# Biases folded into the weights behind a layer norm, and weights prepared in the first step

## The chip, the core and the metric

The kernel runs on one NeuronCore of a Trainium2 chip. The core has a matrix engine (PE), a vector engine (DVE), a scalar engine (ACT), a general one (POOL) and a queue engine (SP) that issues DMAs; each works through its own list in order, and semaphores tie the lists together. The time is the device time of one execution, in microseconds. Before the change it is 2097.22 us, the median of three runs (2095.16 to 2101.71).

## What is computed

64 graphs of 256 nodes with 256 features each go through two layers of a graph convolution and a mixture of experts, in fp32.

```python
x = x + _L0_gnn_ref(_layernorm(x), adj, L0_gnn_W, L0_gnn_b)             # relu(A_norm @ (xn @ W.T + b))
x = x + _L0_ffn_ref(_layernorm(x), sW1, sb1, ..., eW1, eb1, ..., gW, gb)  # shared MLP + 2 of 4 experts, gates softmax(xn @ gW + gb)
x = x + _L1_gnn_ref(_layernorm(x), adj, nodemask, L1_gnn_W, L1_gnn_b)
x = x + _L1_ffn_ref(_layernorm(x), router_w, w1, b1, w2, b2)             # 2 of 8 experts per node
```

The layer norm has neither gain nor offset, so every row of `xn` sums to zero. Five linear maps read such a row and add a bias: the two graph convolutions (`g0`, `g1`), the shared MLP's first layer (`sW1`, `sb1`), the first layer of the four experts (`eW1`, `eb1`) and the gate (`gW`, `gb`).

## The kernel before

The first part, the graph stage, goes over 32 pairs of graphs (512 rows) in a pipeline of four stages; the second part sorts the rows by expert and does the last mixture in units of 256 rows. The change touches the graph stage and what runs ahead of it.

`over_steps` runs 35 steps: four written out, six turns of a loop over four steps, and the rest written out. In one step four pairs are in work: pair a in layer 0's graph convolution, b in layer 0's mixture, c in layer 1's graph convolution, d in the router of layer 1; the next pair is brought in at the end. Each engine has a function `step` of its own in which the order of its work is written out by hand.

Products are made of three single-pass matmuls (`mm3`, L1221 to L1225): each fp32 operand is split into a high part in fp32r (`...h`) and the remainder (`...l`), and high x high, low x high and high x low are summed in PSUM. ACT makes the high part from PSUM (`high`, L465), DVE the low part by subtracting the high part from the bank (`low`, L686), and only then the bank is free again. The weights are split in the same way (`w0h`, `w0l`, out of `stage`).

A linear map of pair a or c (`linear`, L1238) starts each 256-column product with a matmul of ones against a bias row (L1248); `brow` holds the bias in row 0 and the low part in row 32. The layers S1 (shared, two products), E1 (experts, four) and S2 (one) go through `dense` (L1270) and start with a matmul of the bias against 512 ones (L1275). So a step has eight bias matmuls of 256 columns, in T0 (pair a) and T1 (pair c), and seven of 512. The gate's bias is added by DVE in `choices` (L754).

The order on PE in a step, as far as it matters: T0 for the first graph, transposes of `xnB` and of the payload, T0 for the second graph, the gate product GL (L1334), S1 twice, the router RL (L1345), the convolution M0, transposes of `xnY`, E1 twice, S2, T1, E1, the first expert product EP0, E1, the positions (L1367), half of the convolution M1, the transposes of the combine weights `cb` (L1380), the other half, EP1, G (L1390), the transposes of the next rows, the output product O1 (L1403), the transposes of the next adjacency.

DVE makes the low parts (L691, L693, L700), the statistics of four layer norms per step (L706 to L715), the gate and router choices (`choices`, L754 to L866, with `oh2` on L800 and `cb` on L833), and the gating (L951, L955). POOL takes the power -0.5 for each norm (`power`, L1135), adds the residuals in two halves (L1145) and sends pair rows to their experts by eight indirect DMAs per pair (L1160, from the fifth step on). ACT makes the norms (L495) and the high parts, and scales by the degrees (L475, L488).

Ahead of the first step: SP issues the weight loads, waits for all of them, issues sixteen fillers to spare rows of the tables `routed` (L388) and stores the split biases of the last mixture (`bias_parts`, L392). ACT loads the bias rows in twenty DMAs, makes the degrees, waits for all weights, makes the high part of all weights in four pieces (L634) and waits for `bias_parts` (`mb_kept`) before its first step. DVE splits all biases and makes the low part of the weights (L1004 to L1027). PE waits for `w_ready` of seven before its first step.

Of the kernel before, what the change touches and what calls it, by code (L numbers as in the profile page):

```python
# [8 lines left out]
fp32 = mybir.dt.float32  # L9
# [79 lines left out]
B0 = {"g0": 0, "g1": D, "sb1": 2 * D, "eb1": 3 * D, "sb2": 3 * D + E0 * EH1}  # L89
B0_COLS = 3 * D + E0 * EH1 + P  # L90
LOW_ROW = 32

def build(nc, a, out):
# [5 lines left out]
    with ctx:  # L99
# [14 lines left out]
        brow = keep("brow", [P, B0_COLS], f32r)  # L114
# [3 lines left out]
        gb = keep("gb", [P, E0])  # L118
# [17 lines left out]
        btmp = keep("btmp", [P, B0_COLS], f32r, stage_stack)  # L136
# [82 lines left out]
        bias_loaded, o_copied = sem("bias_loaded"), sem("o_copied")  # L219
# [50 lines left out]
        def w0(half, name, lo, cols):  # L270
            c0, _ = W0[name]
            return (w0h, w0l)[half][:, c0 + lo:c0 + lo + cols]

# [81 lines left out]
        def _(sp):  # L355
# [5 lines left out]
            sp.dma_start(k2(col("g0"), KD), kp(a["g0W"])).then_inc(w_loaded, 16)  # L361
            sp.dma_start(k2(col("g1"), KD), kp(a["g1W"])).then_inc(w_loaded, 16)
            sp.dma_start(k2(col("sW1"), KD), kp(a["sW1"])).then_inc(w_loaded, 16)
# [3 lines left out]
            sp.dma_start(k2(col("gW"), KD), kp(a["gW"])).then_inc(w_loaded, 16)  # L367
            for e in range(E0):
                sp.dma_start(k2(col("eW1")[:, e * D:(e + 1) * D], KD), kp(a["eW1"][e])).then_inc(w_loaded, 16)
                c0 = e * P + (e % 2) * EH2  # L370
                if e == 0:
                    sp.wait_ge(w_ready, 1)
                sp.dma_start(col("eW2")[:, c0:c0 + EH2], a["eW2"][e]).then_inc(w_loaded, 16)
# [16 lines left out]
            sp.wait_ge(mb_steps, 1)  # L390
            for i, part in enumerate((mb_hi, mb_lo)):
                sp.dma_start(bias_parts[i], part[:, :].bitcast(fp32)).then_inc(mb_kept, 16)  # L392
# [11 lines left out]
            def step(k):  # L404
# [10 lines left out]
                if starts(k):  # L415
# [3 lines left out]
                    load(nxt)  # L419

# [37 lines left out]
        def _(act):  # L458
# [10 lines left out]

            def high_scaled(job, n, dst, gph, d):  # L470
# [33 lines left out]

            def lead_rows(n):

                for i in range(KD):
                    high(f"xT0k{i}", n, xThA[:, i, :])
# [17 lines left out]
            def step(k):  # L526
# [11 lines left out]
                if B:  # L538
                    for i in range(KD):
                        high(f"xT1k{i}", b, xThB[:, i, :])  # L540
# [21 lines left out]
                if A:  # L562
                    for q in range(2):
                        conv_out(f"M0g{q}", a, xnA, q, dsc[slot(a)][:, 0, :])
                if C_:
                    for i in range(KD):
                        high(f"xT2k{i}", c, xThY[:, i, :])
# [33 lines left out]
                if A:  # L601
                    norm(a, "1", x[slot(a)], xnB)
# [10 lines left out]
            act.wait_ge(w_ready, 2)  # L613
            for row in (0, LOW_ROW):
                for name, src in (("g0", a["g0b"]), ("g1", a["g1b"]), ("sb1", a["sb1"]), ("eb1", a["eb1"]), ("sb2", a["sb2"])):
                    flat = src if len(src.shape) == 1 else src.rearrange("e n -> (e n)")
                    n = flat.shape[0]
                    act.dma_start(bstage[row:row + 1, B0[name]:B0[name] + n], flat.rearrange("(a n) -> a n", a=1)).then_inc(bias_loaded, 16)
# [6 lines left out]
            act.dma_start(gb[:, :], a["gb"].rearrange("(a n) -> a n", a=1).to_broadcast([P, E0])).then_inc(bias_loaded, 16)  # L625
# [5 lines left out]
            act.wait_ge(w_loaded, 16 * 16)  # L631
# [891 lines left out]
```

## Time and profile before

| what | before |
|---|---|
| median of three runs | 2097.22 us |
| the profiled execution | 2095.54 us, span 2093.7 us |
| graph stage, start to about | 1450 us |
| PE busy (share of the span) | 1947.6 us (93%) |
| DVE, ACT, POOL busy | 1365.5 (65%), 1255.5 (60%), 958.1 (46%) us |
| mean granted clock of PE | 0.978 |

The span goes from the first to the last instruction of the program. Busy times are sums over an engine's instructions, without those that only wait or issue. Matmuls are pipelined and their ends are modelled, so that PE's busy share says little about how near it is to its bound. The view in order of time gives for each instruction its start, its length, and in brackets the idle time of its engine before it, with the instruction that ended the wait.

### The profile page before, as it was taken

How to read it: one execution, taken by the hardware profiler on the slowest of the kernel's cores; microseconds unless marked ns; L12 is line 12 of the kernel's file. 1: busy time of each engine (PE TensorE's matmuls, PEld its weight loads, DVE VectorE, ACT ScalarE, POOL GpSimd, SP SyncE). 2: the span in 40 equal slices, each digit the busy share in tenths (PEclk: the TensorE clock that was granted, in tenths of full speed). 3: DMA queues.
4: the chain of work that ended last, by engine and by line, in shares of the span. 5: the costliest groups of instructions: out<-in, count | busy, mean ns of one | idle time of the engine just before them, and what ended most of it. 6: DMA issues, size and time to landing. Idle time of an engine off the chain costs nothing. (4 is left out here: it accounts for less than half of the span.)

```text
span 2093.7 us, 47169 instructions
## 1 busy us (share of the span) xinstructions
PE 1947.6 (93%) x14401; PEld 1818.4 (87%) x14402; DVE 1365.5 (65%) x4566; ACT 1255.5 (60%) x2743; POOL 958.1 (46%) x926
## 2 busy tenths in 40 slices
PE   2899999999999999999999999996599999999997
PEld 2798898898898888888889889985599999999997
DVE  5567876778777777778777787766655555433332
ACT  3566666666665666666666666644355556555554
POOL 2124344444344343444444444534244444677776
PEclk9899999999999999999999999996699999999999
DMA  5101111111111111111111111103443334677775
GB/s 151 31 21 42 42 46 63 57 42 42 58 59 50 43 42 62 58 47 42 52 58 57 42 42 52 37 26 121 114 122 121 119 118 138 120 123 122 120 120 70
DMA packets 125429, 151.43 MB, mean 72 GB/s; under 512 B 18009, under 2 KB 112799, under 8 KB 125218
## 3 DMA queue, kind: packets, MB, share of 16 engines
q1 hardware_dynamic: 84932, 79.95, 13.8%
q0 software_dynamic: 38720, 67.82, 13.6%
q8 instruction: 105, 1.72, 0.4%
q10 hardware_dynamic: 1568, 1.09, 0.2%
q14 instruction: 104, 0.85, 0.1%
HBM read 76.72 MB, written 74.17 MB: 72 GB/s over the span
## 5 line engine op out<-in xcount | busy, mean ns | idle before, releaser
L1135 POOL TENSOR_TENSOR rs<-vp,minus_half 128x4 f32<-128x4 f32 (+1 forms) x128 | 170.8, 1334 | 678.0 <-DVE vp L715 574.2
L1160 POOL DMA_INDIRECT routed<-pay,idx x248 | 242.4, 977 | 88.3 <-issue 88.3
L1195 POOL DMA_INDIRECT out<-ysb,isel x136 | 211.0, 1551 | 81.7 <-DVEq L1105 44.6
L1088 DVE TENSOR_TENSOR hTl<-bank,hTh 128x512 fp32r<-128x512 f32 x136 | 94.1, 692 | 198.7 <-ACT hTh L652 198.7
L1192 POOL DMA_INDIRECT out<-ysb,isel x136 | 133.9, 984 | 183.4 <-DVE ysb L1098 158.4
L652 ACT ACTIVATE hTh<-bank 128x512 fp32r<-128x512 f32 x136 | 81.3, 597 | 211.6 <-PE bank L1426 209.7
L693 DVE SCALAR_TENSOR_TENSOR hl<-bank,hh 128x512 fp32r<-128x512 f32 x192 | 128.0, 679 | 121.2 <-ACT hh L468 121.0
L1444 PE MATMUL bank<-b1r,ones_r 128*128 x544 | 179.8, 330 | 4.8 <-DVE hTl L1088 1.7
L706 DVE BATCH_NORM_STATS2 st<-x 128x6 f32<-128x256 f32 x512 | 177.5, 408 | 2.9 <-DMA x<-in_x 1.7
L1083 DVE TENSOR_TENSOR gTl<-bank,gTh 128x512 fp32r<-128x512 f32 x136 | 94.1, 692 | 123.0 <-ACT gTh L642 121.6
L1224 PE MATMUL bank<-w1l,gTh 128*128 x544 | 154.8, 285 | 0.0
L1223 PE MATMUL bank<-w1h,gTh 128*128 x544 | 154.6, 284 | 0.0
L1225 PE MATMUL bank<-w1h,gTl 128*128 x544 | 154.5, 284 | 0.0
L1224 PE MATMUL bank<-w1l,hTh 128*128 x544 | 153.7, 283 | 0.0
L1223 PE MATMUL bank<-w1h,hTh 128*128 x544 | 153.5, 282 | 0.0
L1225 PE MATMUL bank<-w1h,hTl 128*128 x544 | 153.4, 282 | 0.0
L468 ACT ACTIVATE hh<-bank 128x512 fp32r<-128x512 f32 x192 | 111.2, 594 | 67.8 <-PE bank L1225 67.6
L1223 PE MATMUL bank<-xThB,w0h 128*128 128x512 f32 x384 | 151.5, 395 | 0.0
L1224 PE MATMUL bank<-xTlB,w0h 128*128 128x512 f32 x384 | 151.4, 394 | 0.0
L1225 PE MATMUL bank<-xThB,w0l 128*128 128x512 f32 x384 | 151.1, 393 | 0.0
L1444 PEld LDWEIGHTS bank<-b1r,ones_r 128*128 128x128 f32 x544 | 104.0, 191 | 12.2 <-issue 11.2
L1145 POOL TENSOR_TENSOR x<-x,xnA 128x512 f32<-128x512 f32 x64 | 81.5, 1299 | 64.3 <-ACT xnA L488 63.7
(256 smaller groups left out, 7012.5 us busy)
## 6 DMA issues: line engine op xcount, KB each, us to landing
g<-routed SPq DMA_DIRECT2D x272, 130.5 KB, 2.4
adj<-in_adj SPq DMA_DIRECT2D x31, 512.0 KB, 4.7
x<-in_x SPq DMA_DIRECT2D x31, 512.0 KB, 4.0
out<-ysb,isel POOLq DMA_INDIRECT x272, 3.3
routed<-cst SPq DMA_DIRECT2D x32, 130.5 KB
routed<-pay,idx POOLq DMA_INDIRECT x256, 4.9
w1l<-in_w SPq DMA_DIRECT2D x16, 256.0 KB, 5.8
adj<-in_adj ACTq DMA_DIRECT2D x1, 512.0 KB, 5.2
```

What stands on the lines that cost most here:

```text
L468: nc.scalar.activation(dst, ps[BANK[job]][:, :], func).then_inc(hi_done[BANK[job]], 1)
L693: ins = V.scalar_tensor_tensor(out=dst, in0=bank[:, :], scalar=0.0, in1=hi, op0=op, op1=ALU.subtract)
L706: ins = V.bn_stats(st[q][:, t, :], src[:, t, :])
L1083: V.tensor_tensor(gTl[v][:, :], ps[v][:, :], gTh[v][:, :].bitcast(fp32), ALU.subtract).then_inc(gT_lo, 1)
L1135: G.tensor_tensor(rs[q][:, 0:cols], vp[q][:, 0:cols], minus_half[:, 0:cols], ALU.pow).then_inc(pow_ready[q], 1)
L1160: G.indirect_dma_start(out=routed[i], out_offset=bass.IndirectOffsetOnAxis(ap=idx[s][:, i, t:t + 1], axis=0), in_=pay[s][:, t, :], in_offs ...
L1192: G.indirect_dma_start(out=out, out_offset=at, in_=ysb[q][:, i, :], in_offset=None, bounds_check=TOK - 1, oob_is_err=False).then_inc(retur ...
L1195: G.indirect_dma_start(out=out, out_offset=at, in_=ysb[q][:, i, :], in_offset=None, bounds_check=TOK - 1, oob_is_err=False, compute_op=ALU ...
L1223: mm(o, left[0], right[0], start=start, stop=False)
L1224: mm(o, left[0], right[1], start=False, stop=False)
L1225: return mm(o, left[1], right[0], start=False, stop=stop)
L1444: mm(o, ones_r[:, 0:P], b1r[:, bass.ds(e * D + w * E1 * D, D)], start=True, stop=False)
```

## The change

Because a normed row sums to zero, one can be added to each of its elements: `(xn + 1) @ W'` with `W' = W + c`, where `c = (b - column sum of W) / 256` is one number per column, equals `xn @ W + b`. The rows are lifted by one where their transposes are split (`high_lifted`, `low_lifted`), in all three places where a pair's rows are split in the graph stage. The five biases are folded into `stage` on chip: PE forms bias minus column sum in fp32 (`column_sums`), DVE adds it to the weights (`fold`), and the split into high and low parts follows in four pieces (`split_high`, `split_low`). The bias matmuls of T0, T1, S1 and E1 and the gate's bias go away; S2, whose input is no normed row, keeps its own.

Only the first weight (`g0`) is folded and split ahead of the first step. The others follow in step 0: two column sums on PE behind T0, three high parts on ACT behind the convolution's output, and on DVE two folds, the other biases, three low parts and the gate's packing. PE waits for `w_ready` of three in step 0 and of seven in step 1; ACT waits for `w_ready` of seven and for `bias_parts` in step 0 ahead of the norm of the first pair. On SP the weights come in another order, the loads of the second pair follow them at once, `bias_parts` is stored in step 0, and the fillers are issued in step 1. ACT issues sixteen loads in place of twenty.

```diff
+LIFT = 1.0
+        W0_SPLIT = (0, KD * D, W0["sW2"][0] - E0 * KD * EH1, W0["sW2"][0], W0_COLS)
+        def fold_places(i):
+            return ([("g0", ps[4][:, 0:D])], [("g1", ps[5][:, 0:D]), ("sW1", ps[5][:, D:2 * D]), ("gW", ps[7][:, 0:E0])], [("eW1", ps[6][:, :])])[i]
...
@@ SP
-            sp.wait_ge(w_loaded, 16 * 16)
-            sp.wait_ge(misc, 16)
-            for r in range(2):
-                for e in range(E1):
-                    sp.dma_start(routed[r][E1 * CAP + e * P:E1 * CAP + (e + 1) * P, :], fillers).then_inc(padded, 16)
...
+                if k[1] == 0 and k[2] == 0:
+                    keep_biases()
+                if k[1] == 0 and k[2] == 1:
+                    spare_rows()
@@ ACT
+            def high_lifted(job, n, dst):
+                full(job, n)
+                nc.scalar.activation(dst, ps[BANK[job]][:, :], ACT.Copy, bias=LIFT).then_inc(hi_done[BANK[job]], 1)
+            def split_high(i):
+                lo, hi = W0_SPLIT[i:i + 2]
+                if i < 3:
+                    act.wait_ge(folded, i + 1)
+                else:
+                    act.wait_ge(w_loaded, 8 * 16)
+                nc.scalar.activation(w0h[:, lo:hi], stage[:, lo:hi], ACT.Copy).then_inc(w_hi, 1)
...
                     norm(a, "0", x[0], xnA)
+                    split_high(0)
...
                         conv_out(f"M0g{q}", a, xnA, q, dsc[slot(a)][:, 0, :])
+                    if k[1] == 0 and k[2] == 0:
+                        for i in range(1, 4):
+                            split_high(i)
...
+                    if k[1] == 0 and k[2] == 0:
+                        act.wait_ge(w_ready, 7)
+                        act.wait_ge(mb_kept, 2 * 16)
                     norm(a, "1", x[slot(a)], xnB)
...
-            act.wait_ge(w_loaded, 16 * 16)
-            for i in range(4):
-                cols = slice(i * W0_COLS // 4, (i + 1) * W0_COLS // 4)
-                nc.scalar.activation(w0h[:, cols], stage[:, cols], ACT.Copy).then_inc(w_hi, 1)
-            act.wait_ge(mb_kept, 2 * 16)
             over_steps(act, step)
@@ DVE
+            def low_lifted(job, n, dst, hi):
+                dve.wait_ge(hi_done[BANK[job]], val(n, HI_USES[BANK[job]], HI_USE[job]))
+                V.scalar_tensor_tensor(out=dst, in0=ps[BANK[job]][:, :], scalar=LIFT, in1=hi, op0=ALU.add, op1=ALU.subtract)\
+                    .then_inc(bank_free[BANK[job]], 1)
...
-                    after(V.tensor_tensor(ch["lg"][:, 0:T, 0:E0], gates[:, :, 0:E0], gb[:, :].unsqueeze(1).to_broadcast([P, T, E0]), ALU.add))
+                    after(V.tensor_copy(ch["lg"][:, 0:T, 0:E0], gates[:, :, 0:E0]))
...
+            def fold(i):
+                dve.wait_ge(fold_sum, i + 1)
+                for ins in [V.scalar_tensor_tensor(out=w, in0=sums, scalar=1.0 / (LIFT * D), in1=w, op0=ALU.mult, op1=ALU.add)
+                            for w, sums in fold_views(i)]:
+                    pass
+                ins.then_inc(folded, 1)
...
+                if k[1] == 0 and k[2] == 0:
+                    for i in range(1, 3):
+                        fold(i)
+                    other_biases()
+                    for i in range(1, 4):
+                        split_low(i)
+                    gate_weights()
                 if A:
                     dve.wait_ge(x1_ready, val(a, 2, 2))
                     stats(a, "1", x[slot(a)])
@@ PE
-                        mm(o, ones_r[:, 0:P], brow[:, B0[bias]:B0[bias] + D], start=True, stop=False)
...
-                dense(n, f"E1e{i}", e_blocks, [(xThB[:, k, :], xTlB[:, k, :]) for k in range(KD)], B0["eb1"] + i * EH1)
+                dense(n, f"E1e{i}", e_blocks, [(xThB[:, k, :], xTlB[:, k, :]) for k in range(KD)], None)
+            def column_sums(i):
+                pe.wait_ge(fold_in[i], 16 * (1, 3, 4)[i])
+                sums = fold_products(i)
+                for o, bias, parts in sums:
+                    mm(o, ones_r[:, 0:P].bitcast(fp32), bias, start=True, stop=False)
+                    for k, part in enumerate(parts):
+                        ins = mm(o, minus_ones[:, :], part, start=False, stop=k == KD - 1)
+                ins.then_inc(fold_sum, 1)
...
-                    linear(a, "T0", "xT0", xThA, xTlA, "g0", "g0", (1,))
+                    linear(a, "T0", "xT0", xThA, xTlA, "g0", (1,))
+                if k[1] == 0 and k[2] == 0:
+                    column_sums(1)
+                    column_sums(2)
```

## Rows read from the trace of the kernel before

**Rows 1.** Stretches: length; busy time and instructions by engine, granted clock, DMA share, GB/s.

```profile
17.00:27.70 10.70, 0.00 (x0) 0.00 (x0) 10.48 (x18) 3.40 (x4) 0.00 (x0) 1.00 0.84 205
32.60:59.50 26.90, 15.90 (x84) 13.79 (x84) 13.04 (x39) 13.42 (x32) 6.11 (x6) 0.84 0.14 40
...
200.00:600.00 400.00, 389.55 (x2754) 356.33 (x2753) 305.09 (x1140) 258.93 (x590) 176.51 (x186) 1.00 0.15 50
```

**Rows 2.** Groups of TensorE: line, tiles, shapes, count | busy us, mean ns | idle before, releaser.

```profile
L1275 PE MATMUL bank<-ones_r,brow 128*128 128x512 f32 x224 | 93.7, 418 | 0.0
...
L1248 PE MATMUL bank<-brow,ones_r 128*128 128x256 f32 x256 | 76.8, 300 | 11.9 <-issue 8.2 <-DVE ATl L691 2.0 <-DVE xTlY L691 1.7
```

**Rows 3.** PE in order of time, one step: start us, us, what [idle before <-releaser].

```profile
648.90 0.39 PE L1403 MATMUL bank<-o_bias,cbT 128*128 128x256 f32 x1 [0.66 <-DVE hl L955]
...
659.19 0.27 PE L1334 MATMUL bank<-gWp,xThB 128*128 128x8 f32 x1
...
662.69 0.39 PE L1275 MATMUL bank<-ones_r,brow 128*128 128x512 f32 x1
662.92 0.39 PE L1223 MATMUL bank<-xThB,w0h 128*128 128x512 f32 x1
...
684.81 0.60 PE L1380 MATMUL bank<-cst,cb 128*16 128x128 f32 x4
...
691.23 0.39 PE L1403 MATMUL bank<-o_bias,cbT 128*128 128x256 f32 x1 [0.72 <-DVE hl L955]
```

**Rows 4.** DVE in order of time in the same step.

```profile
657.06 0.88 DVE L700 SCALAR_TENSOR_TENSOR TlA<-bank,dsc,ThA 128x256 fp32r<-128x256 f32 x2 [1.81 <-ACT ThA L475]
657.85 1.28 DVE L691 TENSOR_TENSOR xTlB<-bank,xThB 128x512 fp32r<-128x512 f32 x2
...
665.24 1.29 DVE L693 SCALAR_TENSOR_TENSOR hl<-bank,hh 128x512 fp32r<-128x512 f32 x2 [3.21 <-ACT hh L468]
...
670.54 0.69 DVE L691 TENSOR_TENSOR xTlY<-bank,xThY 128x512 fp32r<-128x512 f32 x1 [1.76 <-ACT xThY L468]
...
672.39 0.23 DVE L791 TENSOR_TENSOR ch_r<-ch_r,cst 128x64 f32<-128x64 f32 x1
...
674.55 1.18 DVE L800 TENSOR_TENSOR ch_oh<-ch_r,cs_b 128x64 f32<-128x64 f32 x1
...
684.46 0.17 DVE L833 TENSOR_TENSOR cb<-ch_c,cb 128x16 fp32r<-128x16 f32 x1
```

**Rows 5.** POOL, and last ACT, in order of time in the same step.

```profile
661.33 1.01 POOL L1135 TENSOR_TENSOR rs<-vp,minus_half 128x4 f32<-128x4 f32 x1 [7.20 <-DVE vp L715]
...
672.10 0.96 POOL L1160 DMA_INDIRECT routed<-pay,idx  x1 [0.30 <-issue]
673.09 2.55 POOL L1145 TENSOR_TENSOR x<-x,xnA 128x512 f32<-128x512 f32 x2
...
662.65 2.08 ACT L495 ACTIVATE xnY<-x,rs 128x256 f32<-128x256 f32 x4 [0.82 <-POOL rs L1137]
```

**Rows 6.** DVE and POOL in order of time, in a late and in the second step.

```profile
1146.49 3.33 DVE L791 TENSOR_TENSOR ch_r<-ch_r,cst 128x64 f32<-128x64 f32 x1
...
75.09 1.15 DVE L789 TENSOR_TENSOR ch_r<-ch_r,cs_m 128x64 f32<-128x64 f32 x1
...
1146.18 0.96 POOL L1160 DMA_INDIRECT routed<-pay,idx  x1 [0.31 <-issue]
...
74.87 2.54 POOL L1145 TENSOR_TENSOR x<-x,xnA 128x512 f32<-128x512 f32 x2 [22.16 <-ACT xnA L488]
```

**Rows 7.** ACT and PE in order of time, at the start.

```profile
30.51 2.07 ACT L495 ACTIVATE xnA<-x,rs 128x256 f32<-128x256 f32 x4 [10.11 <-DMA bias_parts<-mb_lo]
...
59.55 0.55 PE L1248 MATMUL bank<-brow,ones_r 128*128 128x256 f32 x1 [1.35 <-DVE ATl L691]
```

**Rows 8.** DVE in order of time, second step and last steps.

```profile
86.34 0.69 DVE L693 SCALAR_TENSOR_TENSOR hl<-bank,hh 128x512 fp32r<-128x512 f32 x1 [1.46 <-ACT hh L468]
...
1372.16 0.69 DVE L693 SCALAR_TENSOR_TENSOR hl<-bank,hh 128x512 fp32r<-128x512 f32 x1 [1.98 <-ACT hh L468]
```

More of the change, by code:

```diff
@@ L218, in build @@
         mb_kept = sem("mb_kept")
-        bias_loaded, o_copied = sem("bias_loaded"), sem("o_copied")
+        bias_loaded, rows_in = sem("bias_loaded"), sem("bias_rows_in")
+        fold_in = [sem(f"fold_in{i}") for i in range(3)]
+        fold_sum, folded = sem("fold_sum"), sem("folded")
         misc = sem("setup_steps")
@@ L383, in _, with spare_rows, keep_biases @@
             fillers = cst[:, C_PAD:C_PAD + ROW]
-            sp.wait_ge(w_loaded, 16 * 16)
-            sp.wait_ge(misc, 16)
-            for r in range(2):
-                for e in range(E1):
-                    sp.dma_start(routed[r][E1 * CAP + e * P:E1 * CAP + (e + 1) * P, :], fillers).then_inc(padded, 16)
-            sp.wait_ge(mb_steps, 1)
-            for i, part in enumerate((mb_hi, mb_lo)):
-                sp.dma_start(bias_parts[i], part[:, :].bitcast(fp32)).then_inc(mb_kept, 16)
+            def spare_rows():
+                sp.wait_ge(misc, 16)
+                for r in range(2):
+                    for e in range(E1):
+                        sp.dma_start(routed[r][E1 * CAP + e * P:E1 * CAP + (e + 1) * P, :], fillers).then_inc(padded, 16)
+            def keep_biases():
+                sp.wait_ge(mb_steps, 1)
+                for i, part in enumerate((mb_hi, mb_lo)):
+                    sp.dma_start(bias_parts[i], part[:, :].bitcast(fp32)).then_inc(mb_kept, 16)
             def load_experts():
@@ L613, in _ @@
             act.wait_ge(w_ready, 2)
+            row_of = lambda src: (src if len(src.shape) == 1 else src.rearrange("e n -> (e n)")).rearrange("(a n) -> a n", a=1)
+            for name, src in (("g0", a["g0b"]), ("g1", a["g1b"]), ("sb1", a["sb1"]), ("gb", a["gb"]), ("eb1", a["eb1"])):
+                flat = row_of(src)
+                act.dma_start(bstage[0:1, B0[name]:B0[name] + flat.shape[1]], flat).then_inc(rows_in, 16)
             for row in (0, LOW_ROW):
[L615 to L618, printed above, removed]
+                act.dma_start(bstage[row:row + 1, FOLDED:FOLDED + P], row_of(a["sb2"])).then_inc(bias_loaded, 16)
             for r0 in (0, 4, 8):
@@ L872, in lead_rows, with gate_weights @@
+            def gate_weights():
+                dve.wait_ge(w_ready, 6)
+                for half in range(2):
+                    ins = V.tensor_copy(gWp[:, :, half * E0:(half + 1) * E0], w0(half, "gW", 0, KD * E0).bitcast(fp32).rearrange("p (k e) -> p k e", k=KD))
+                ins.then_inc(w_ready, 1)
             def lead_rows(n):
                 for i in range(KD):
-                    low(f"xT0k{i}", n, xTlA[:, i, :], xThA[:, i, :].bitcast(fp32))
+                    low_lifted(f"xT0k{i}", n, xTlA[:, i, :], xThA[:, i, :].bitcast(fp32))
@@ L903, in step @@
                     for i in range(KD):
-                        low(f"xT1k{i}", b, xTlB[:, i, :], xThB[:, i, :].bitcast(fp32))
+                        low_lifted(f"xT1k{i}", b, xTlB[:, i, :], xThB[:, i, :].bitcast(fp32))
                 if C_:
@@ L916, in step @@
                     if C_:
-                        low(f"xT2k{i}", c, xTlY[:, i, :], xThY[:, i, :].bitcast(fp32))
+                        low_lifted(f"xT2k{i}", c, xTlY[:, i, :], xThY[:, i, :].bitcast(fp32))
                     go()
@@ L1236, in transposes, with linear @@
                     filled(job, ins)
-            def linear(n, name, xt, h, l, w, bias, graphs=range(2)):
+            def linear(n, name, xt, h, l, w, graphs=range(2)):
                 if 0 in graphs:
@@ L1312, in step @@
                     lead_adj(a)
+                    pe.wait_ge(w_ready, 3)
+                if k[1] == 0 and k[2] == 1:
+                    pe.wait_ge(w_ready, 7)
                 if A:
-                    linear(a, "T0", "xT0", xThA, xTlA, "g0", "g0", (0,))
+                    linear(a, "T0", "xT0", xThA, xTlA, "g0", (0,))
                 if B:
@@ L1354, in step @@
                     experts_in(b, 1)
-                    dense(b, "S2", [W("sW2", i * P, P) for i in range(KD)], H[0:2], B0["sb2"])
+                    dense(b, "S2", [W("sW2", i * P, P) for i in range(KD)], H[0:2], 0)
                 if C_:
-                    linear(c, "T1", "xT2", xThY, xTlY, "g1", "g1")
+                    linear(c, "T1", "xT2", xThY, xTlY, "g1")
                 if B:
```

102 lines of the change are left out of this document (60 added, 42 removed).

## The prediction

> **What bounds the kernel now.** I read the stretches first, then the costliest groups of TensorE, then one ordinary step in order of time on every engine. In 200 to 600 us, which is ordinary steps only, PE is busy 389.55 of 400 us at a granted clock of 1.00 (the 2.4 GHz level), DVE 305.09, ACT 258.93, POOL 176.51 [rows 1]. That looks like a kernel bound by PE, and 480 bias matmuls stand in its list [rows 2], of which 448 go. But the ends of matmuls are modelled, so a short wait of PE hides behind the matmul before it; whether PE is the bound must be read from who is late at each meeting point. One step takes 691.23 - 648.90 = 42.33 us [rows 3], and in it PE meets DVE three times:
>
> 1. The gate product (L1334) starts at 659.19; the last low part of the rows that it reads ends at 657.85 + 1.28 = 659.13 [rows 3, 4]. PE starts 0.06 us after DVE: it waited for DVE.
> 2. The transposes of the combine weights (L1380) start at 684.81; DVE's `cb` ends at 684.46 + 0.17 = 684.63 [rows 3, 4]. The slack is 0.18 us.
> 3. The expert output product (L1403) waits 0.72 us for DVE's `gl` [rows 3].
>
> So PE and DVE are level, and the question is what DVE waits for. After the low part of the rows DVE makes layer norm statistics, and POOL, idle for 7.20 us, waits for these and nothing else (661.33) [rows 5]. POOL then takes the power, sends eight scatters (the last at 672.10) and adds the two halves of the residual (673.09 to 675.64) [rows 5]. DVE's `oh2` (L800) starts at 674.55 and ends at 675.73, 0.09 us after POOL's last add; an operation of the same kind and shape, L791, takes 0.23 us [rows 4, 5]: it stood still until POOL was through. From there to `cb` DVE works through its list; after `cb` come statistics, gating, `gl`, the low rows of the next pair, statistics, POOL's power, ACT's norm into the payload, and `ThA`, for which DVE waits 1.81 us (657.06), then the low part again [rows 4]. This ring through DVE, POOL and ACT is one step long and no matmul of the removed kind lies on it. PE runs beside it.
>
> **Removed from each step.** Six bias matmuls of 512 columns (two S1, four E1) and eight of 256 (T0, T1). From L1275 at 662.69 to the next matmul at 662.92 is 0.23 us [rows 3]; half the columns I put at 0.115 us, an estimate from that row. So 6 x 0.23 + 8 x 0.115 = 2.30 us per step of PE's time, 74 us over 32 steps. That is the ceiling. Where it lies decides:
>
> - T0's four (0.46 us) lie before the gate product, which waits for DVE already. Worth nothing in an ordinary step.
> - S1's two (0.46 us): DVE waits 3.21 us for ACT's S1 halves, but ACT comes to these from `xnY`, which waited for POOL (662.65) and ends at 664.73, and S1 is read at once after that [rows 4, 5]. Nothing directly. What follows on PE (convolution, transposes of the third norm) comes up to 0.46 us earlier, and with it `xTlY`, for which DVE waits 1.76 us [rows 4].
> - E1's four and T1's four (0.92 + 0.46 us): DVE reaches L800 perhaps half a microsecond earlier, at about 674.0. That is inside POOL's two adds (673.09 to 675.64), so L800 still ends at 675.7, and `cb` stays where it is. The 1.84 us saved between the gate product and the transposes turn into a wait of PE for `cb`, about 1.7 us, a new line in the list of waits.
>
> An ordinary step therefore gains 0, between -0.1 and +0.2 us (the slack at `cb`). Steps that are not ordinary gain something:
>
> - At the head of a loop turn PE is late by itself: 8.2 us of "issue" ahead of L1248 [rows 2]. Two of T0's bias matmuls lie between that and `ThA`: 0.23 us in each of about five, 1.2 us.
> - In two steps L791 got caught: it starts 0.31 us after the last send began and takes 3.33 us; in the ordinary step it starts 0.29 us after and takes 0.23 [rows 4, 5, 6]. Of the 3.1 us, 1.0 would have been lost at L800 and about 0.5 in the wait ahead of it, so 1.6 us a step are at stake. With `xTlY` earlier L791 comes earlier against POOL and gets by. I take one of the two, 1.6 us (0 to 3.2).
> - In the first and last steps POOL sends nothing or PE is the late one: DVE waits 1.46 us for the last expert in step 1, and 1.98 us in the last steps [rows 8]. There the 1.84 us count: step 1 1.8, step 3 1.5 (0 to 1.8), the two steps without a T0 ahead 3.7, the last T1 0.5. Sum 7.5 us.
>
> **Operations that change form.** The rows' low part adds one before it subtracts: the two-operation form takes 1.29 us for two (665.24), the present one 1.28 (657.85) [rows 4]. Nothing. The gate's add becomes a copy from PSUM, both under 0.2 us. The high part on ACT gets a constant bias; no row shows that form. Between 0 and 0.1 us each, I take 0, since scale and bias are constants as in the present form; of the six per step only `xThY` stands directly ahead of a waiting DVE. By the Trainium skill (ScalarE: Activation LUTs, What ACT_TABLE_LOAD costs) an operand by pointer adds about 93 ns and an immediate none, which would make it 0; no run here shows it.
>
> **Moved out of the start.** Before, ACT's first norm (30.51) waits 10.11 us for the landing of `bias_parts`, queued on SP behind sixteen fillers, behind all weights and DVE's preparations; between 17.0 and 27.7 DVE was busy 10.48 us with these, ACT 3.40 with the high parts [rows 1, 7]. Now the norm needs only the power, which was there by 17.0, when DVE began to prepare. It moves by some 14 us (30.5 to 16.5; ACT issues four loads fewer ahead of it). Of the moved work the fold and split of the first weight lie beside the norm. The rest goes into step 0:
>
> - PE: column sums of 3,084 columns in fp32, in its queue ahead of the first convolution, so the residual and the second norm stand behind them. No row has a plain fp32 matmul of this width: at the pace of the row above 1.4 us, at that of the slowest row of PE (0.55 us for 256 columns, 59.55 [rows 7]) 6.6 us. I take the upper, since that row too comes out of a pause. DVE's statistics and folds run beside it, so it costs nothing as long as DVE is the later one; without that cover up to 6.6 us.
> - DVE: four folds of 512 at 0.65 [rows 4] = 2.6, and 9 of the 10.5 us, together some 12 us, ahead of statistics for which the second norm waits. ACT's second norm waits for the seventh `w_ready` and for `bias_parts`; behind it in ACT's queue stand the transposed adjacency and with it T0 of step 1. SP holds step 1's loads behind the same, which is covered: they are needed a step later.
> - POOL's adds and power of step 0 fall beside it and can hold DVE's two-input operations for up to 4 us, as they hold L800.
>
> In 32.6 to 59.5 DVE is busy 13.04 us of 26.9 [rows 1]; about half of the 13.9 idle lies where the moved work now is. So T0 of step 1, at 59.55 [rows 7], moves by 14 - (12 - 7) - 1.5 (half of the 4, less what was held before) = 7.5 us; from 3 (all held, sums uncovered in part) to 11.
>
> **Sum.** 7.5 + 7.5 + 1.2 + 1.6 = 17.8 us off the profiled execution's 2095.54 is 2077.7; this run lies 1.7 under the median of 2097.22, so 2079. Own range 2070 to 2088.
>
> **Rivals.**
>
> *The lock is let go between POOL's two adds.* If L800 comes before the first add ends (about 674.36), it could run between them and end 1.2 us earlier; `cb` and the ring follow, 25 steps x 1.2 = 30 us, 2049. For it: in the second step (75.09) a DVE operation that came 0.22 us into POOL's first add ended after 1.15 us, with the first half [rows 6]. Against it: L791 at 1146.49 began inside a send and ended 3.33 us later, past the send and both adds that follow [rows 6]. In the second step POOL's second add still had to wait for ACT; in ordinary steps both are ready when the first starts. By the Trainium skill (SBUF — State Buffer, Who interferes with whom) the shared port pair is held for one whole instruction of whoever issues first. By that sentence the 2049 would be the time; 1146.49 does not agree with it where POOL's instructions stand back to back. 0.08.
>
> *PE is the bound after all.* Then the whole 74 us come off, with the start 2016. For it 97% busy; against it the three meeting points. 0.03.
>
> *The start gives nothing.* The moved work fills step 0 up to the old 59.55; without the 7.5 and with the long steps as they are, 2088 to 2097. 0.13.
>
> *Slower: L791 gets caught in every step.* It passes with 0.02 us to spare today. If `xTlY` comes later against POOL (the biased high part costs 0.1 us and PE's earlier start does not make up for it), it is held past both adds and each of 25 steps takes 1.6 us more: 2079 + 40 = 2119. It decides at 0.02 us later. Against it: S1's 0.46 us work the other way. 0.12.
>
> **How the numbers follow.** Forecast 0.64. About 0.3% (6 us) is what a measurement can tell from no change: faster 0.64 + 0.08 + 0.03 = 0.75, same 0.13, slower 0.12. The range reaches from the lock's 2049 to 2094 and leaves out the ceiling, the slow case and a little of the start.
>
> **What would show it.** Right: L1248 gone, PE busy in 200 to 600 us down by some 20 us at the same number of steps, a wait of PE for `cb` of 1.5 us or more in nearly every step, L800 ending with POOL's second add, 42.3 us between L1403's waits; T0 of step 1 at about 52. Wrong: steps clearly under 42 us (lock or PE), L791 of 3 us in many steps (slower), T0 of step 1 not before 57 (start).

## The result and the profile after

The changed kernel takes 2119.41 us (median of 7 runs, 2109.47 to 2123.59), the kernel before beside it 2098.62 us (7 runs, 2095.16 to 2102.51); the ratio is 1.0089, 95% interval 1.0067 to 1.0111. It is slower by about 19 us by this ratio (20.8 by the medians); forecast were 18 us less. The profiled execution has a span of 2119.8 us.

Two marks of the forecast are there. In order of time, ACT and PE of the changed kernel at the start (answers to [rows 7]; start us, us, what, idle before and its releaser):

```profile
15.32 2.07 ACT L538 ACTIVATE xnA<-x,rs 128x256 f32<-128x256 f32 x4 [3.39 <-POOL rs L1223]
...
51.94 0.55 PE L1309 MATMUL bank<-w0h,xThA 128*128 128x256 f32 x1 [1.35 <-DVE ATl L745]
```

The first norm starts 15.2 us earlier, T0 of step 1 at 51.94, 7.6 us earlier (forecast: 7.5, "at about 52"). The gate product of the first step starts at 58.4 us in place of 66.2. So the loss is behind the start. From there to the last gate product it took 1323.0 us before and takes 1359.5 now: the five steps (counted from gate product to gate product) that contain the head of a loop turn 248.1 us in place of 222.3 (+25.8), the other 21 from the fifth gate product to the thirty-first 907.9 in place of 895.7 (+12.2), the steps at both ends 1.5 less. Behind the last gate product it is 2.6 us less (704.5 and 701.9).

The stretches of the changed kernel (columns as in [rows 1]; the last but two is TensorE's granted clock):

```profile
488.90:491.10 2.20, 2.20 (x19) 2.16 (x19) 2.01 (x11) 2.20 (x10) 0.06 (x1) 1.00 0.89 300
491.10:494.60 3.50, 3.50 (x10) 2.72 (x9) 0.64 (x2) 2.32 (x6) 2.56 (x4) 0.51 0.08 30
446.70:448.90 2.20, 2.20 (x19) 2.11 (x19) 2.01 (x11) 2.20 (x10) 0.01 (x1) 1.00 0.99 335
448.90:452.40 3.50, 3.50 (x22) 3.02 (x20) 0.69 (x2) 2.31 (x7) 2.56 (x4) 1.00 0.03 10
200.00:600.00 400.00, 371.43 (x2538) 333.85 (x2539) 299.85 (x1086) 252.50 (x576) 169.97 (x180) 0.97 0.15 49
```

In 200 to 600 us PE is busy 371.43 us, 18.1 less than in [rows 1]; forecast were some 20. But the clock is 0.97, not 1.00. The first four rows are two neighbouring steps, each from its gate product on. In the step at 446.7 S1 runs at 1.00 (2.4 GHz); in the one at 488.9 the clock falls behind the gate product to 0.51 (the 1.2 GHz level). PE in both (start us, us):

```profile
449.34 0.39 PE L1309 MATMUL bank<-xThB,w0h 128*128 128x512 f32 x1
449.57 0.39 PE L1310 MATMUL bank<-xTlB,w0h 128*128 128x512 f32 x1
...
491.76 0.63 PE L1309 MATMUL bank<-xThB,w0h 128*128 128x512 f32 x1
492.19 0.63 PE L1310 MATMUL bank<-xTlB,w0h 128*128 128x512 f32 x1
```

They start 0.43 us apart in place of 0.23. In the granted clock of the trace of before there is one fall between the fourth and the thirty-first gate product; in that of after there are 21, 13 of them within 4 us behind the start of a gate product. Just ahead of it PE waits longer than before: from the start of T0's last matmul to that of the gate product, with four transposes between them, it is 0.96 us in the median of these steps, before the change 0.58. First the last T0 matmul of the kernel before in the step of [rows 3], where the gate product starts at 659.19; then the changed kernel's quiet step and its step with the fall, which have the same wait:

```profile
658.60 0.28 PE L1225 MATMUL bank<-w0h,xTlA 128*128 128x256 f32 x1
```

```profile
445.79 0.28 PE L1311 MATMUL bank<-w0h,xTlA 128*128 128x256 f32 x1
...
446.75 0.27 PE L1435 MATMUL bank<-gWp,xThB 128*128 128x8 f32 x1
...
487.95 0.28 PE L1311 MATMUL bank<-w0h,xTlA 128*128 128x256 f32 x1
...
488.90 0.27 PE L1435 MATMUL bank<-gWp,xThB 128*128 128x8 f32 x1
```

What such a fall costs shows on DVE, POOL and ACT in the same two steps:

```profile
457.83 0.69 DVE L753 SCALAR_TENSOR_TENSOR xTlY<-bank,xThY 128x512 fp32r<-128x512 f32 x1 [1.50 <-ACT xThY L511]
...
459.42 0.22 DVE L849 TENSOR_TENSOR ch_r<-ch_r,cs_m 128x64 f32<-128x64 f32 x1
...
460.69 0.68 DVE L747 SCALAR_TENSOR_TENSOR hl<-bank,hh 128x512 fp32r<-128x512 f32 x1
461.29 1.98 DVE L860 TENSOR_TENSOR ch_oh<-ch_r,cs_b 128x64 f32<-128x64 f32 x1
...
472.01 0.17 DVE L893 TENSOR_TENSOR cb<-ch_c,cb 128x16 fp32r<-128x16 f32 x1
...
460.65 2.54 POOL L1231 TENSOR_TENSOR x<-x,xnA 128x512 f32<-128x512 f32 x2
...
501.35 0.69 DVE L753 SCALAR_TENSOR_TENSOR xTlY<-bank,xThY 128x512 fp32r<-128x512 f32 x1 [2.55 <-ACT xThY L511]
...
502.94 2.50 DVE L849 TENSOR_TENSOR ch_r<-ch_r,cs_m 128x64 f32<-128x64 f32 x1
...
516.00 0.17 DVE L893 TENSOR_TENSOR cb<-ch_c,cb 128x16 fp32r<-128x16 f32 x1
...
499.99 0.84 ACT L531 ACTIVATE xnA<-bank,dsc 128x256 f32<-128x256 f32 x2 [0.60 <-PE bank L1311]
500.72 1.08 ACT L511 ACTIVATE xThY<-bank 128x512 fp32r<-128x512 f32 x2
...
502.80 2.54 POOL L1231 TENSOR_TENSOR x<-x,xnA 128x512 f32<-128x512 f32 x2
```

Slow S1 makes the convolution late, ACT's `xnA` waits for PE, `xThY` and `xTlY` follow: `xTlY` starts 12.45 us behind the gate product in place of 11.08. So L849 (L789 of before), which in the quiet step passes 1.23 us ahead of POOL's adds, starts 0.14 us into them and is held for 2.50 us. `cb` starts 27.10 us behind the gate product in place of 25.26. The step shown goes on to the head of a loop turn and takes 50.8 us; the eight ordinary steps with a fall take 44.0 to 44.4 us in place of 42.2. In all 13 steps with a fall L849 is held for some 2.5 us. Four more ordinary steps, each right behind a loop head (8, 12, 16 and 20 by their gate products), take 43.3 to 44.2 us without a fall: there another DVE operation is caught, for 3.2 to 3.3 us, past POOL's last send and both adds.

The steps with a loop head are long for another reason as well. PE at the head of the first turn:

```profile
352.15 0.38 PE L1309 MATMUL bank<-w0h,xThA 128*128 128x256 f32 x1 [1.85 <-issue]
...
352.72 0.28 PE L1310 MATMUL bank<-w0l,xThA 128*128 128x256 f32 x1
355.06 0.37 PE L1311 MATMUL bank<-w0h,xTlA 128*128 128x256 f32 x1 [2.06 <-issue]
355.24 0.41 PE L1309 MATMUL bank<-w0h,xThA 128*128 128x256 f32 x1
```

Before there was one pause of "issue" at this place ([rows 2]: 8.2 us in five turns). Now a second follows five matmuls later, and behind it the clock is down. The page counts transfers of instructions by queue. I take `q8` for PE's, since it is the one that moves when only PE's list is edited, while the other (`q14`) stays at 104. First the kernel before, then the one after (packets, MB, share):

```profile
q8 instruction: 105, 1.72, 0.4%
```

```profile
q8 instruction: 109, 1.79, 0.4%
```

### The profile page after: what moved, and what is told of

It reads as the page before. It is cut to its first block and busy times, and to the rows that moved or that the text cites. A ratio compares the mean times of both kernels' runs of the same rounds, so it can differ in the third digit from the quotient of the medians.

```text
span 2119.8 us, 46337 instructions
## 1 busy us (share of the span) xinstructions
PE 1941.5 (92%) x13983; PEld 1791.2 (85%) x13984; DVE 1383.8 (65%) x4573; ACT 1254.2 (59%) x2743; POOL 960.4 (45%) x926
## 5 line engine op out<-in xcount | busy, mean ns | idle before, releaser
L1309 PE MATMUL bank<-xThB,w0h 128*128 128x512 f32 x384 | 168.6, 439 | 0.0
L1310 PE MATMUL bank<-xTlB,w0h 128*128 128x512 f32 x384 | 162.7, 424 | 0.0
L1311 PE MATMUL bank<-xThB,w0l 128*128 128x512 f32 x384 | 161.5, 421 | 0.0
L760 DVE SCALAR_TENSOR_TENSOR TlA<-bank,dsc,ThA 128x256 fp32r<-128x256 f32 x128 | 55.9, 478 | 85.4 <-ACT ThA L518 85.4
```

The lines of the kernel that those rows point to most:

```text
L1309: mm(o, left[0], right[0], start=start, stop=False)
L1310: mm(o, left[0], right[1], start=False, stop=False)
L1311: return mm(o, left[1], right[0], start=False, stop=stop)
```

## The experiments

Theory: (1) with T0's bias matmuls gone PE has less to do ahead of the gate product, and the clock falls behind it; the slow S1 then brings DVE into POOL's adds. (2) The loop's code lies elsewhere in PE's list, and each turn has one pause more. Rivals: the lifted forms or the moved start cost the time; the clock alone makes the long turns.

| kernel | median us (runs) | ratio to before, 95% interval | falls behind a gate product | turn steps, mean us | ordinary step, median us | last T0 matmul to gate product, median us |
|---|---|---|---|---|---|---|
| before | 2098.5 (19) | | 0 | 44.5 | 42.3 | 0.58 |
| after | 2119.4 (7) | 1.0089 (1.0067 to 1.0111) | 13 | 49.6 | 44.0 | 0.96 |
| `f_all` | 2105.3 (10) | 1.0023 (1.0008 to 1.0038) | 0 | 45.3 | 42.3 | 0.55 |
| `f_T0` | 2098.2 (10) | 0.9993 (0.9977 to 1.0009) | 0 | 44.2 | 42.3 | 0.55 |
| `f_rest` | 2120.5 (4) | 1.0096 (1.0069 to 1.0122) | 11 | 45.6 | 42.6 | 0.96 |
| `pad16` | 2121.0 (4) | 1.0118 (1.0073 to 1.0162) | 8 | 49.4 | 42.3 | 0.96 |
| `pad40` | 2106.3 (8) | 1.0050 (1.0032 to 1.0067) | 13 | 45.8 | 44.1 | 0.96 |
| `b_noT0` | 2120.6 (4) | 1.0114 (1.0091 to 1.0137) | 11 | 45.4 | 43.9 | 0.97 |
| `f_T0_place` | 2081.5 (4) | 0.9932 (0.9915 to 0.9948) | 0 | 44.6 | 42.3 | 0.54 |
| `f_T0_order` | 2050.0 (5) | 0.9776 (0.9754 to 0.9797) | 0 | 43.2 | 41.1 | 0.54 |
| `pad40_order` | 2051.4 (4) | 0.9787 (0.9762 to 0.9811) | 2 | 43.3 | 41.1 | 0.96 |
| `b_order` | 2088.2 (4) | 0.9949 (0.9929 to 0.9969) | 0 | 44.1 | 42.2 | 0.57 |

Steps run from gate product to gate product in the profiled execution: five with a loop head, 21 others between the fifth and the thirty-first; "falls" are those within 4 us behind a gate product from the fourth to the thirtieth, and the last column is over the same 27. Each ratio is to runs of the kernel before beside that kernel (medians 2095.6 to 2098.6 us).

**PE's work put back: `f_all`, `f_T0`, `f_rest`.** Each product's first matmul is made twice; `f_all` does so in T0, T1, S1 and E1, `f_T0` in T0, `f_rest` in T1, S1 and E1. The added matmuls move the loop's code too: in all three the second pause at the loop heads is gone. So they are to be compared by their falls and ordinary steps. The edit of `f_all`:

```diff
+                            if k == 0 and name in ('T0', 'T1'):
+                                mm(o, h[:, k, cols], W(w, 0, D)[0], start=True, stop=True)
                             ins = mm3(o, (h[:, k, cols], l[:, k, cols]), W(w, k * D, D), k == 0, k == KD - 1)
...
+                if job[:2] in ('S1', 'E1'):
+                    mm(o, weights[0][0], rights[0][0], start=True, stop=True)
```

> The changed kernel, with one matmul more in front of every product of T0, T1, S1 and E1 (the product's own first one, made twice), so that PE has as much work in a step as before the change; the lifted forms, the fold and the moved start stay. Theory (TensorE's granted clock): with the work back, the clock stays at 1.0 through the gate product and S1, the ordinary steps that took 44.1 us take 42.3, and the start's 7 us remain: 2088 to 2095. Rival (the lifted forms or the moved start cost the time): nothing changes, 2116 to 2122. Rival (the pauses of PE at the head of a loop turn, two of 2 us in place of one): ordinary steps without a fall of the clock were 42.3 already; the five turns decide, and they stay at 49 to 50 us if the second pause stays, which gives 2105 to 2115.

> The changed kernel with the doubled first matmul in T0's four products only (4 x 256 columns, 0.46 us, ahead of the gate product). Theory, form 1 (the wait of PE ahead of the gate product decides): no fall of the clock in S1 of ordinary steps, 2090 to 2100. Theory, form 2 (PE's work in the whole step decides): 0.46 of 2.30 us are back, the number of ordinary steps with a fall goes from 13 to 9 to 11, 2108 to 2118. Rival of the lifted forms: 2116 to 2122.

> The changed kernel with the doubled first matmul in S1, E1 and T1 only (1.84 us, all behind the gate product). Theory, form 1 (the wait ahead of the gate product decides): falls in S1 as in the changed kernel, 2112 to 2122. Theory, form 2 (the whole step decides): 1.84 of 2.30 us are back, at most 4 ordinary steps with a fall, 2090 to 2102. Rival of the lifted forms: 2116 to 2122.

The stretch of 200 to 600 us in `f_all`, `f_T0` and `f_rest`:

```profile
200.00:600.00 400.00, 389.35 (x2767) 356.53 (x2765) 305.00 (x1161) 261.20 (x595) 174.25 (x185) 1.00 0.15 49
```

```profile
200.00:600.00 400.00, 375.05 (x2667) 340.63 (x2666) 310.16 (x1148) 260.42 (x598) 174.34 (x186) 1.00 0.15 49
```

```profile
200.00:600.00 400.00, 387.01 (x2667) 348.27 (x2667) 301.89 (x1119) 253.38 (x576) 170.58 (x180) 0.98 0.15 49
```

`f_T0` has 375.05 us of PE work and a clock of 1.00; `f_rest` has 387.01, more work, and a clock of 0.98 with 11 falls behind gate products. So it isn't the amount of work in the step but what stands ahead of the gate product: form 1, on the numbers of both. A fall mostly costs 2.7 us in `f_rest`, 45.0 us against 42.3. In every run with such falls, each comes behind one of the long waits of the last column (0.80 us or more). The runs don't tell the wait apart from the four matmuls themselves, since one takes the place of the other. `f_all` keeps every lifted form and the moved start, and its ordinary steps take 42.33 us in the median, before's 42.32: the lifted forms cost nothing. Its time is above the expected range, though, and `f_T0`, whose last gate product comes 11.5 us earlier than before's, gains nothing in all. From the last gate product to the end it takes 719.5 us, `f_all` 709.8, the kernel before 704.5: `f_T0` loses its gain in the last mixture, `f_all` part of it there and part (4.0 us) in its turn steps. The transposes of the hidden rows in `f_T0` (group as in [rows 2], from 1500 us on), and then the page's row of instruction transfers:

```profile
L1531 PE MATMUL bank<-cst,hf 128*128 128x128 f32 x528 | 79.8, 274 | 8.9 <-issue 8.6
```

```profile
q8 instruction: 122, 2.00, 0.4%
```

**The place of the code: `pad16`, `pad40`, `f_T0_place`.** Waits that are long fulfilled are put into PE's list, two to an instruction: 16 or 40 ahead of the loop over steps in the changed kernel; 238 between the graph stage and the last mixture in `f_T0`, where PE waits anyway. The traces of `pad16` and `pad40` have 8 and 20 wait instructions more.

```diff
+            for _ in range(pads):
+                eng.wait_ge(w_ready, 7)
             with eng.Fori(0, TURNS) as j:
```

> The changed kernel with sixteen instructions more in PE's list right ahead of the loop over steps (waits that are long fulfilled), so that the loop's code lies sixteen instructions later; nothing in the loop is changed. Theory of the place in the code: the second pause of 2 us, six matmuls behind the head of each turn, moves or goes away; without it a turn's step takes 44 to 46 us in place of 49 to 50, and the time is 2095 to 2105. Theory of the clock alone: the pauses and the ordinary steps stay as they are, 2116 to 2122.

> The changed kernel with forty waits more (twenty instructions of PE) ahead of the loop over steps. Sixteen waits (eight instructions) moved the second pause of the loop turn four matmuls nearer to the head of the loop; twenty instructions move the place at which it comes ahead of the head. Theory of the place: one pause per turn, the turns' steps 44 to 46.5 us in place of 49 to 51, so 15 to 25 us less than the changed kernel, 2096 to 2106, while ordinary steps with a fall of the clock behind the gate product (44.1 us) remain, since nothing ahead of the gate product is changed. Rival (the clock makes the long turns, not the second pause): 2115 to 2122.

> The changed kernel with the doubled first matmul in T0's four products, and 119 instructions more in PE's list between the graph stage and the last mixture, where PE waits for the table of rows. The graph stage of the kernel without these 119 ended 11.5 us before that of the kernel before the change, and its last mixture lost it again by pauses of PE (issue, 8.6 us at the transposes of the hidden rows alone). Theory of the place in the code: the loops of the last mixture lie elsewhere and their pauses go, 2080 to 2088. Rival (the last mixture is slow for another reason, such as an earlier start): 2094 to 2100, and the pauses stay.

PE at the head of a turn in `pad16`:

```profile
1056.86 0.38 PE L1311 MATMUL bank<-w0h,xThA 128*128 128x256 f32 x1 [1.44 <-issue]
1059.66 0.37 PE L1312 MATMUL bank<-w0l,xThA 128*128 128x256 f32 x1 [2.43 <-issue]
```

Eight instructions more, and the second pause comes after one matmul in place of five: four matmuls, each with its weight load, are eight instructions. It stays at one place of the program while the loop moves across it. It still costs as much, and `pad16` takes 2121.0 us (2110.9 to 2133.7), the time of the rival, though the pause moved as the theory has it. In `pad40` the place lies ahead of the head. The same head there:

```profile
352.79 0.38 PE L1311 MATMUL bank<-w0h,xThA 128*128 128x256 f32 x1 [1.86 <-issue]
```

One pause is left, turn steps take 45.8 us in place of 49.6 and the time is down to 2106.3, while the 13 falls behind gate products stay. That is 8 us less than the changed kernel by the two ratios, 13 by the medians; I had expected 15 to 25. In `f_T0_place` the pauses of the last mixture go in the same way; its answers to the two rows of `f_T0`:

```profile
L1533 PE MATMUL bank<-cst,hf 128*128 128x128 f32 x532 | 79.9, 272 | 0.8 <-issue 0.5
```

```profile
q8 instruction: 105, 1.72, 0.4%
```

It takes 2081.5 us, and 2083.2 (6 runs) when run once more:

> f_T0_place once more, beside the other order of POOL's work: 2079 to 2087 by its four runs (2079.21 to 2087.7).

105 packets of 1.72 MB are 16.4 KB each. By the Trainium skill (Advanced Engine Details and Errata, ISA Cache) a line of an engine's instruction cache is 16 KB, 256 instructions; the packets agree with that size. That a loop head shortly ahead of a line's end needs two fetches in a row is my reading of the moved pause; no run shows the fetch itself. Nor does the count alone tell of a second pause: up to the last gate product `f_all` has 86 of these packets and one pause a turn, the changed kernel 85 and two, the kernel before 81 and one.

**The mirror: `b_noT0`.**

```diff
-                        mm(o, ones_r[:, 0:P], brow[:, B0[bias]:B0[bias] + D], start=True, stop=False)
+                        if name != "T0":
+                            mm(o, ones_r[:, 0:P], brow[:, B0[bias]:B0[bias] + D], start=True, stop=False)
...
-            over_steps(pe, step)
+            over_steps(pe, step, 64)
```

> The kernel before the change without the bias matmuls of T0 alone (the bias of the first graph layer is left out of the computation), with 32 instructions put in ahead of the loop so that the loop's head lies where it lay. No lifted form, no fold, the start as before. Theory (0.46 us less of PE's work ahead of the gate product lets the clock fall behind it): ordinary steps of 44 us appear, 10 to 15 of them, and the time rises by 15 to 28 us, 2113 to 2126. Rival (the clock falls only with the change's other parts; the wait of PE ahead of the gate product grows by 0.46 us and nothing else happens): 2095 to 2101.

Measured 2120.6 us, 11 falls behind gate products, nine of them in ordinary steps, which then take 45.1 us. Taking 0.46 us out of the kernel before, with no lifted form and the old start, makes it as slow as the whole change does, if by another sum: a fall costs 2.8 us here, and there is no second pause. The rivals of the forms and of the start are out.

**The ring: `f_T0_add`, `f_T0_order`, `pad40_order`, `b_order`.** First POOL's adds of the first layer's residual are cut to half their columns (`f_T0_add`, which leaves the other half out of the sum), then moved between the fourth and the fifth send. The edit of the order:

```diff
+                split = active(e) and A
                 if active(e):
-                    send(e)
+                    send(e, 0, 4 if split else 2 * T)
                 if A:
                     residual(a, "M0", xnA, x1_ready)
+                if split:
+                    send(e, 4)
```

> As f_T0_place, but POOL adds only half the columns of the first layer's residual (the other half of the columns keeps x; this part of the computation is left out, and rows go to other experts for it). Theory of the ring: L800 and the operations beside it are held by DVE's neighbour until POOL's two adds are through; with the adds 1.27 us shorter, cb comes 1.2 us earlier and an ordinary step takes 41.0 to 41.3 us in place of 42.2: 25 to 33 us less than f_T0_place, 2050 to 2063. Rival (PE or another engine sets the ordinary step): 0 to 5 us less.

`f_T0_add` takes 2032.6 us (4 runs, ratio 0.9702, 0.9685 to 0.9718), ordinary steps 40.5: some 49 us less than `f_T0_place`, more than expected. DVE and POOL there:

```profile
438.61 0.24 DVE L860 TENSOR_TENSOR ch_oh<-ch_r,cs_b 128x64 f32<-128x64 f32 x1
...
437.96 1.48 POOL L1232 TENSOR_TENSOR x<-x,xnA 128x256 f32<-128x256 f32 x2
```

L860 is not held at all, though it starts 0.65 us into the two adds, shortly before the first of them ends (0.74); the whole 1.74 us come off the step. I had left 0.5 of it held.

> As f_T0_place, but POOL adds the first layer's residual between the fourth and the fifth of its eight sends, not behind the eighth. Nothing is left out. The halves of xnA are there 5.85 us after the gate product's start plus 4 us (ACT ends them 9.6 us after it, POOL's adds began 13.9 after it), so the adds run from about 9.8 to 12.4, where DVE waits 1.49 us for xThY. Theory (DVE's two-input operations on SBUF are held while POOL adds, wherever that is): L800 is not held and takes 0.24 us in place of 1.98, the one behind the first xTlY (0.22 us) is held for about 0.7 to 1.3 us: an ordinary step loses 0.4 to 1.7 us, 41.8 to 40.5 us, and the time is 2040 to 2072. Rival (the held time is only moved, to DVE's operations around the sends): an ordinary step of 42.0 to 42.5 and 2076 to 2088.

> As pad40 (the changed kernel with its loop moved by twenty instructions, no matmul doubled), and POOL's adds between the fourth and the fifth send. Theory (the 1.8 us of a step with a fall of the clock are DVE's operations falling into POOL's adds): with the adds elsewhere, a fall behind the gate product costs less than 1.2 us of a step, and the kernel comes within 10 us of f_T0_order, 2045 to 2075. Rival (the slow matmuls themselves cost the 1.8 us): steps with a fall stay 1.8 us over those without, and the kernel stays 20 us or more above f_T0_order.

> The kernel before the change with POOL's adds of the first layer's residual between the fourth and the fifth send, and nothing else. It tells what the removed matmuls are worth once POOL's adds are out of the way. Theory (ring): before the change, too, the ring through DVE and POOL set the ordinary step, so it shortens as in f_T0_order, until PE, with 2.30 us more of work, is the bound: PE's busy share of 97% at 42.3 us leaves some 1 us, so 41.1 to 41.6 us a step, 2060 to 2075; the change is then worth 10 to 25 us. Rival (PE was the bound before the change): steps stay at 42.2 or more, 2090 to 2098, and the change is worth 40 us with the other order.

DVE and POOL in an ordinary step of `f_T0_order`:

```profile
438.77 0.85 DVE L844 SCALAR_TENSOR_TENSOR ch_r<-ch_oh,ch_key 128x64 f32<-128x64 f32 x1
...
442.23 0.27 DVE L860 TENSOR_TENSOR ch_oh<-ch_r,cs_b 128x64 f32<-128x64 f32 x1
...
437.00 2.54 POOL L1231 TENSOR_TENSOR x<-x,xnA 128x512 f32<-128x512 f32 x2 [1.10 <-ACT xnA L531]
439.69 0.99 POOL L1246 DMA_INDIRECT routed<-pay,idx  x1 [0.15 <-issue]
```

L844 is held for 0.63 us, until the adds end at 439.54, and L860 no longer: 1.71 won, 0.63 lost, and the step takes 41.1 us. `pad40_order`, with no matmul doubled, is as fast: only two falls behind gate products are left, in steps of 42.00 and 42.31 us. Without a fall `f_T0_order` takes 41.06 and 41.39 us in the same two steps. So a fall costs 0.9 us there, not 1.8. That there are so few I had not expected, and the wait ahead of the gate product doesn't explain it: it is as long as in the changed kernel. In a step without a fall (tenth gate product), the clock being 1.00 from 427.65 to 432.00:

```profile
426.69 0.28 PE L1316 MATMUL bank<-w0h,xTlA 128*128 128x256 f32 x1
...
427.65 0.27 PE L1440 MATMUL bank<-gWp,xThB 128*128 128x8 f32 x1
```

The changed kernel has such steps as well, 446.7 above for one. So the longer wait is what the falls need, by all the runs here, but in which of the steps with it the clock falls is not shown. The speed of `pad40_order` owes as much to the few falls as to what each costs.

`b_order` gave neither expected result: steps as long as the rival said, the time a little under its range. PE's transposes of `cb` and DVE's `cb` there:

```profile
471.71 0.60 PE L1383 MATMUL bank<-cst,cb 128*16 128x128 f32 x4
...
471.07 0.17 DVE L833 TENSOR_TENSOR cb<-ch_c,cb 128x16 fp32r<-128x16 f32 x1
```

`cb` is there 0.47 us before PE comes to it: with POOL's adds out of the way, PE alone sets 42.2 us. Before the change, two bounds of the ordinary step lay within 0.1 us of each other, PE's own work and the ring. Of each alone nothing comes off a step; of both together 1.1 to 1.2 us. Most of the 10 us that `b_order` gains come off other steps: those behind a loop head and those in which DVE was caught, 42.5 to 44.2 us before, now 42.2 to 42.3.

With the other order (and its loop moved) the change is worth some 35 us, by the ratios of 0.9949 and 0.9787; without it, it costs 19. `f_T0_order` and `pad40_order` beat both kernels.

## Why the prediction was wrong, point by point

- **What bounds the kernel, and "an ordinary step gains 0".** Right, for one reason more than I gave. Without a fall and away from a loop head a step mostly takes 42.15 to 42.3 us after the change, L860 ends with POOL's second add ([rows 4, 5]; 463.27 against 463.19 above). I put the ring as the bound and PE beside it; `b_order` shows PE at the same height.
- **"T0's four lie before the gate product, which waits for DVE already. Worth nothing."** This is the step that failed. In time they are worth nothing; but what stands there in their place is a longer wait of PE ahead of the gate product (0.96 us in place of 0.58), and behind it the clock falls to the 1.2 GHz level in 13 of 27 steps. `f_T0` and `b_noT0` show it from both sides. Between `pad40` and `f_T0_place` it is 23.6 us to the last gate product (1402.75 and 1379.15 us). Why the clock falls in some of these steps and not in others stays open. I costed an edit at nothing, named the wait that hides it, and didn't ask what the clock does in that wait.
- **"At the head of a loop turn ... 1.2 us" gain.** Wrong in sign: +25.8 us in five turns, by the second pause and the clock behind it; `pad40` takes 18.9 of it away (248.1 to 229.2). That the change moves the loop in PE's list was in no term of the sum.
- **Rival "slower: L791 gets caught in every step".** Its time, 2119, came true by luck: it was 25 steps of 1.6 us, and the loss is falls and second pauses. Its mechanism (`xTlY` late, DVE held past both adds) came true in part: L849 is caught in the 13 steps with a fall, 8 of them ordinary ones, L851 (L791 of before) itself in two steps behind a loop head. Its trigger was wrong: I looked to ACT's lifted form and a margin of 0.02 us; it is PE at half its clock, 1.4 us late.
- **The start, 7.5 us.** Right: 7.6 at T0 of step 1, 7.8 at the first gate product, 6.9 at the fourth. The first norm moved 15.2 us in place of 14, and 7.6 of them were lost again in step 0 in place of 6.5.
- **PE's wait for `cb`.** I said 1.5 us or more in nearly every step; it is 0.4 in 8 of 9. The rest stands earlier, as a wait for the bank that DVE's `s2l` frees. PE's waits of the changed kernel in 200 to 600 us (in total, times, longest):

```profile
PE bank L1309 <- DVE s2l L747: 10.3, 9, 1.9
PE bank L1481 <- DVE cb L893: 3.4, 8, 0.5
```

- **First and last steps, 7.5 us, and the caught L791, 1.6.** Too high: without falls (`f_T0_place2`, which has T0's four matmuls back) it is 5.0 us from the first to the last gate product, loop turns included, and 1.0 behind it.
- **The lifted forms cost 0.** Right (`f_all`). The high part with its constant bias, for which there was no row, takes 0.608 us in the median of the 64 `xThY`, the form before 0.609.
- **Rival "lock let go between POOL's adds".** Not with adds of 1.27 us: L860 starts in the first and ends with the second. With the shorter adds of `f_T0_add` it passed where the first ends. By the Trainium skill (SBUF — State Buffer, Who interferes with whom) a DVE instruction with at most one input in SBUF, outside the two-port modes, doesn't contend with POOL; the trace agrees: `hl` (one input from a bank) takes 0.68 us inside the adds (460.69), L860 (two inputs in SBUF) 1.98.
- **The sum.** With both side effects undone the kernel takes 2081.5 and 2083.2 us, the forecast was 2079. That is 14 us below the runs of the kernel before beside it, where the sum had 17.8. So the sum of what the change does by itself was some 4 us too high; two effects that it has on its surroundings, 36 to 38 us against the changed kernel, were missing.

## What to carry to other kernels

Before work is taken from an engine that waits for others anyway, ask what its longer wait does: here TensorE's clock fell right behind it in many steps, and four matmuls a step that were "worth nothing" were worth some 23 us in all. When the trace shows an engine level with a ring through others, take from both or from none. After every edit of a program with loops, look at the pauses of "issue" at the loop heads: 20 and 119 instructions more ahead of loops took 0.4 and 0.6% off the kernel's time (`pad40` against the changed kernel, `f_T0_place` against `f_T0`).

## What the runs showed of the hardware

- TensorE's granted clock fell to the 1.2 GHz level behind sixteen small gate matmuls in a step in which PE's longest shown wait was under 1 us (446.7 to 488.9: 0.85, 0.67 and 0.42 us); with T0's four matmuls put back in front of them no fall came behind them in any of 27 steps (`f_T0`). The same wait ahead of them, 0.96 us in the median, went with 13 falls in one kernel and with 2 in another (`pad40`, `pad40_order`).
- A second pause of 1.8 to 2.8 us of PE behind a branch back, at a fixed place of the program: eight instructions moved it by four matmuls (`pad16`), and with twenty it was gone (`pad40`).
- DVE operations with two inputs in SBUF were held over two POOL adds of 1.27 us back to back, for 2.50 us (L849), and over a send and both adds for 3.28 us (L851 in the eighth step). With adds of 0.74 us, one that started 0.09 us before the end of the first was not held (`f_T0_add`).
